# Batch boundary: second head's keys by two exchanging transfers, layer norm's passes on ScalarE spread over steps, latents between value products

**Profiler page.** The page is one execution under the profiler, slowest core; times in us unless marked ns, Lnnn a source line. Parts: engine busy times, 40 slices in busy tenths (PEclk is TensorE's granted clock), DMA queues, the critical chain, the costliest instruction groups (busy, mean ns, idle before and its releaser), DMA issues.

```text
span 1270.5 us, 18841 instructions
## 1 busy us (share of the span) xinstructions
PE 1173.9 (92%) x5680; PEld 799.8 (63%) x5680; DVE 1020.7 (80%) x1382; ACT 696.1 (55%) x1582; POOL 692.0 (54%) x510
## 2 busy tenths in 40 slices
PE   6889999999999999999999999999767999999995
PEld 4655565556556556556655655656436888888885
DVE  2689999899899989989998998999634666766664
ACT  2466565565656566566666666665433545445552
POOL 1355566665756666575666557657414344444354
PEclk8899999999999999999999999999977999999998
DMA  6178687778868777787887788688861011111010
GB/s 261 28 189 188 147 200 184 191 183 199 197 164 203 188 183 182 193 200 170 200 191 181 175 199 201 166 191 190 201 179 67 17 47 36 50 50 35 31 34 34
DMA packets 107406, 188.16 MB, mean 148 GB/s; under 512 B 29800, under 2 KB 67056, under 8 KB 106736
## 3 DMA queue, kind: packets, MB, share of 16 engines
q1 hardware_dynamic: 107376, 187.80, 60.2%
HBM read 44.06 MB, written 9.44 MB: 42 GB/s over the span
## 4 chain that ended last, share of the span: by engine, by line
PE 43%; DVE 15%; SPq 11%; issue 11%; POOL 11%; ACT 4%; DMA 3%; POOLq 0%; DVEq 0%; ACTq 0%
SPq L328 10%; PE u_bank L478 7%; DVE arena L946 4%; PE s_bank L617 4%; PE s_bank L619 4%; PE s_bank L618 4%; PE q_bank L448 3%; PE s_bank L514 3%; PE s_bank L516 3%; PE s_bank L515 3%; DVE neg_max L994 3%; POOL q_lo L1215 2%; PE q_bank L430 2%; POOL roped L1220 2%; DVE rot L931 2%
## 5 line engine op out<-in xcount | busy, mean ns | idle before, releaser
L776 ACT ACTIVATE arena<-s_bank,neg_max 128x512 f32<-128x512 f32 x512 | 347.1, 684 | 237.4 <-DVE neg_max L994 234.5
L994 DVE TENSOR_REDUCE neg_max<-s_bank 128x2 f32<-128x1024 f32 x256 | 307.0, 1199 | 37.8 <-PE s_bank L516 37.1
L946 DVE STREAM_TRANSPOSE arena<-arena 128x1024 f32<-128x1024 f32 x256 | 315.3, 1232 | 12.7 <-ACT arena L776 9.8
L478 PE MATMUL u_bank<-arena,v_lat 128*64 128x512 f32 x1024 | 250.4, 611 | 11.6 <-DMA arena<-arena 11.5
L1215 POOL TENSOR_TENSOR q_lo<-roped,q_hi 128x512 fp32r<-128x512 f32 x128 | 167.1, 1305 | 170.1 <-ACT q_hi L739 170.1
L514 PE MATMUL s_bank<-k_hi,q_hi 128*128 128x512 f32 x512 | 214.2, 418 | 12.0 <-ACT arena L776 8.9
L516 PE MATMUL s_bank<-k_hi,q_lo 128*128 128x512 f32 x512 | 202.1, 395 | 0.0
L515 PE MATMUL s_bank<-k_lo,q_hi 128*128 128x512 f32 x512 | 202.0, 394 | 0.0
L1254 POOL TENSOR_TENSOR u_lo<-arena,u_hi 128x512 fp32r<-128x512 f32 x64 | 89.2, 1394 | 167.7 <-ACT u_hi L839 166.9
L448 PE MATMUL q_bank<-cq,wq_split 128*128 128x512 f32 x384 | 132.0, 425 | 28.2 <-DVE rot L931 11.1
L478 PEld LDWEIGHTS u_bank<-arena,v_lat 128*64 128x64 f32 x1024 | 62.9, 137 | 134.2 <-issue 116.2
(11 more groups left out here) (147 smaller groups left out, 2152.6 us busy)
## 6 DMA issues: line engine op xcount, KB each, us to landing
arena<-arena SPq DMA_DIRECT2D x1024, 128.0 KB, 2.4
inv_b<-inv_scratch SPq DMA_DIRECT2D x128, 128.0 KB, 3.4
x_t<-in_xT SPq DMA_DIRECT2D x8, 512.0 KB, 5.6
x_b<-in_x SPq DMA_DIRECT2D x8, 512.0 KB, 6.0
x_scratch<-z SPq DMA_DIRECT2D x8, 512.0 KB, 3.9
x_t<-x_scratch SPq DMA_DIRECT2D x8, 512.0 KB, 4.0
x_b<-x_scratch SPq DMA_DIRECT2D x8, 512.0 KB, 3.2
out<-z SPq DMA_DIRECT2D x8, 512.0 KB, 3.2
```

What stands on the lines that cost most here:

```text
L478: mm = pe.matmul(u_bank[64 * h:64 * h + 64, :], v_lat[:, kt], rhs, start=(kt == 0), stop=(kt == TT - 1))
L776: e = act.activation(probs[:, k % 2, m * SEQ:(m + 1) * SEQ], s_bank[k % 2][:, m], ACT.Exp, bias=neg_max[:, S.buf, j:j + 1], accum_out=sums ...
L946: dve.transpose(rows[:, k // 2, 8 * (k % 2):8 * (k % 2) + 8], probs[:, k % 2].rearrange("p (a g c) -> p a g c", a=8, g=4)).then_inc(turned ...
L994: dve.tensor_reduce(neg_max[:, S.buf, 2 * k:2 * k + 2], s_bank[k % 2][:], AX.X, ALU.max, negate=True).then_inc(rowmax[k], 1)
```

**Timings so far.**

| what | value |
|---|---|
| time, median of 3 | 1271.43 us |
| profiled execution: its time / its span | 1272.29 / 1270.5 us |
| attention half: first to last start of the score matmuls (L514) | 31.8 to 907.5 us |
| busy: PE / DVE / ACT / POOL | 92% / 80% / 55% / 54% |
| first row maximum of the step of pair 6 / 7 | 777.62 / 795.37 us |
| the same of pair 0 / 1 / 2 / 3 / 4 / 5 of the next batch | 809.81 / 821.86 / 834.34 / 846.83 / 861.34 / 873.39 us |
| the same of pair 5 / 6 one batch earlier | 763.96 / 777.62 us |

**Task.**

```python
# attention, per batch of 512 rows
q = (x @ wq_a_w + wq_a_b) @ wq_b_w + wq_b_b            # 16 heads, 128 plain + 64 rotary columns
ckv = x @ wkv_a_w + wkv_a_b                            # 64 latent + 64 rotary columns, shared by all heads
kv = (compressed_kv @ wkv_b_w + wkv_b_b)               # keys and values of each head out of the latents
scores = einsum('bqhd,bkhd->bhqk', qf, kf) / sqrt(128)
probs = softmax(scores); out = einsum('bhqk,bkhd->bqhd', probs, v)
x = layernorm(x + out @ wo_w + wo_b)                   # (x - mean) / sqrt(var + 1e-5)
x = layernorm(x + ffn(x))
```

**Change tried.** The second head's keys are no longer computed: ScalarE starts two transfers that copy rows 0 to 63 of the first head's high and low keys to rows 64 to 127 of the second head's, and the reverse. The copy of the transposed value latents goes from VectorE to ScalarE. The layer norm's statistics are made in two halves in two steps, the power moves into the middle of GpSimd's query work one step earlier than before, and the two wide passes of GpSimd become four activations of ScalarE with a scale and a shift, a step after that; VectorE makes the shift. In the step of pair 6, TensorE does all four value products before the first latent projection, which before stood after two of them; the query product of the first half moves behind the first two value products.

```diff
-        k_hi = sb("k_hi", [P, 2, SEQ], F32R)
-        k_lo = sb("k_lo", [P, 2, SEQ], F32R)
+        k_split = sb("k_split", [P, 2, 2, SEQ], F32R)
+        k_hi, k_lo = k_split[:, :, 0], k_split[:, :, 1]
...
# TensorE
                         if S.pair == 0:
-                            pe.wait_ge(k_lo_set[1], S.b1)
+                            pe.wait_ge(k_swapped, S.count("swapped", S.b * 32 + 32))
...
                     if k == 2:
-                        if latents is not None:
-                            query(Q, 1)
                         if T is not None:
                             values_of(T, 0)
                             values_of(T, 1)
-                        if Q is not None and latents is None:
+                        if Q is not None:
                             query(Q, 1)
+                        if latents is not None:
+                            values_of(T, 2)
+                            values_of(T, 3)
                         if latents is not None:
 
                             pe.wait_ge(q_evac[1], Q.n2)
                             latent(0, q_bank, latents)
                     if k == 3:
-                        if T is not None:
+                        if T is not None and latents is None:
                             values_of(T, 2)
                             values_of(T, 3)
...
# ScalarE
+            def key_swapped(V):
+                act.wait_ge(k_lo_set, V.b1)
+                for to in (slice(0, RANK), slice(RANK, P)):
+                    src = slice(RANK, P) if to.start == 0 else slice(0, RANK)
+                    act.dma_start(k_split[to, 1].rearrange("p s q -> p (s q)").bitcast(F32),
+                                  k_split[src, 0].rearrange("p s q -> p (s q)").bitcast(F32)).then_inc(k_swapped, 16)
+
+            def values_out(V):
+                act.wait_ge(v_turned, V.b1)
+                act.copy(v_next[:], q_bank[:].rearrange("p (k r) -> p k r", k=TT)[:, :, ROPE:P]).then_inc(v_next_set, 1)
...
+            def normalise_rows(M):
+                act.wait_ge(shift_set, M.b1)
+                for q in range(TT):
+                    last = act.activation(z[:, q], z[:, q], ACT.Identity, bias=shift[:, q:q + 1], scale=rstd[:, q:q + 1])
+                last.then_inc(x1_set, 1)
...
                         if U is not None:
                             u_high(U)
+                        if M is not None and M.pair == PAIRS - 1:
+                            normalise_rows(M)
...
                             act.wait_ge(scores[3], S.n1)
-                            key_high(values, 1)
+                            key_swapped(values)
                     if k == 3:
+                        if values is not None:
+                            values_out(values)
                         if Q is not None:
                             query_high(Q, 1)
...
# VectorE
+            def shifts(M):
+                dve.wait_ge(rstd_set, dve.snap(2 * M.b + 2))
+                dve.scalar_tensor_tensor(out=shift[:], in0=mv[:, :, 0], scalar=-1.0, in1=rstd[:], op0=ALU.mult,
+                                         op1=ALU.mult).then_inc(shift_set, 1)
...
+                        if N is not None and N.pair == PAIRS - 1:
+                            some_stats(N, 2)
+                        if M is not None and M.pair == PAIRS - 1:
+                            shifts(M)
...
                         if values is not None:
-                            key_low(values, 0)
-                        if O is not None and O.pair == PAIRS - 1:
-                            all_stats(O)
+                            key_low(values)
+                        if N is not None and N.pair == PAIRS - 1:
+                            all_means(N)
...
                         if O is not None and O.pair == PAIRS - 1:
-                            all_means(O)
+                            some_stats(O, 0)
                         if latents is not None:
                             key(latents, q_bank)
-                        if values is not None:
-                            key_low(values, 1)
-                            values_out(q_bank, values)
...
# GpSimd
                 query_low(Q, 0)
+                if N is not None and N.pair == PAIRS - 1:
+                    pool.wait_ge(var_set, pool.snap(N.b + 1))
+                    pool.tensor_tensor(rstd[:], var_e[:], minus_half[:], ALU.pow).then_inc(rstd_set, 2)
+                    pool.wait_ge(rstd_set, pool.snap(2 * N.b + 2))
...
-                if N is not None and N.pair == PAIRS - 1:
-                    normalise_rows(N.b)
```

More of the change, by code:

```diff
@@ L104, in program @@
         minus_half = sb("minus_half", [P, TT])
+        shift = sb("shift", [P, TT])
         lat = sb("lat", [P, SEQ])
         cq = sb("cq", [P, SEQ], F32R)
-        k_hi = sb("k_hi", [P, 2, SEQ], F32R)
-        k_lo = sb("k_lo", [P, 2, SEQ], F32R)
+        k_split = sb("k_split", [P, 2, 2, SEQ], F32R)
+        k_hi, k_lo = k_split[:, :, 0], k_split[:, :, 1]
         v_lat = sb("v_lat", [P, TT, RANK])
@@ L182, in program @@
         k_read, k_full = sem("k_read"), sem("k_full")
-        k_hi_set, k_lo_set = sems("k_hi_set", 2), sems("k_lo_set", 2)
+        k_hi_set, k_lo_set, k_swapped = sem("k_hi_set"), sem("k_lo_set"), sem("k_swapped")
         v_next_set, v_set = sem("v_next_set"), sem("v_set")
@@ L190, in program @@
             sem("stats_set"), sem("mv_set"), sem("var_set"), sem("rstd_set"), sem("x1_set"))
-        x1_stored = sem("x1_stored")
+        x1_stored, shift_set = sem("x1_stored"), sem("shift_set")
         qproj = sems("qproj", 3)
@@ L276, in run @@
             def run(items, n, q=True, latents=None, values=None):
-                at = [items.get(n - k) for k in (-1, 0, 1, 2, 3, 4, 5)]
+                at = [items.get(n - k) for k in (-1, 0, 1, 2, 3, 4, 5, 6)]
                 step(at[1], at[0] if q else None, *at[2:], latents=latents, values=values)
-            first = {p: Item(eng, 0, p) for p in range(6)}
-            for n in range(5):
+            first = {p: Item(eng, 0, p) for p in range(7)}
+            for n in range(6):
                 run(first, n)
@@ L286, in batch @@
                     nb = eng.snap(b + 1)
-                    items |= {PAIRS + p: Item(eng, nb, p) for p in range(6)}
-                for n in range(5, PAIRS):
+                    items |= {PAIRS + p: Item(eng, nb, p) for p in range(7)}
+                for n in range(6, PAIRS):
                     run(items, n, more or n < PAIRS - 1, items[PAIRS] if more and n == PAIRS - 2 else None,
@@ L291, in batch @@
                 if more:
-                    for n in range(PAIRS, PAIRS + 5):
+                    for n in range(PAIRS, PAIRS + 6):
                         run(items, n)
@@ L494, in project, with step @@
                 mm.then_inc(o_done, 1)
-            def step(S, Q, R, T, U, O, N, latents=None, values=None):
+            def step(S, Q, R, T, U, O, N, M, latents=None, values=None):
                 for k in range(BLOCKS):
@@ L501, in step @@
                         if S.pair == 0:
-                            pe.wait_ge(k_lo_set[0], S.b1)
+                            pe.wait_ge(k_lo_set, S.b1)
                     if k == 2:
@@ L739, in query_high, with key_high @@
                 act.copy(q_hi[:, Q.buf, h], roped[:, h]).then_inc(q_hi_set[h], 1)
-            def key_high(V, h):
+            def key_high(V):
                 act.wait_ge(k_full, V.b1)
[L743 to L747, removed]
+                act.activation(k_hi[:, 0], k_rope[:], ACT.Identity, scale=SCALE).then_inc(k_hi_set, 1)
+            def key_swapped(V):
[7 more added lines that the diff above has]
+                act.copy(v_next[:], q_bank[:].rearrange("p (k r) -> p k r", k=TT)[:, :, ROPE:P]).then_inc(v_next_set, 1)
             def values_in(T):
@@ L781, in step @@
                             u_high(U)
+                        if M is not None and M.pair == PAIRS - 1:
+                            normalise_rows(M)
                     if k == 1 and values is not None:
                         act.wait_ge(scores[1], S.n1)
-                        key_high(values, 0)
+                        key_high(values)
                     if k == 2:
@@ L803, in _ @@
             query_high(first, 0)
-            key_high(first, 0)
+            key_high(first)
             query_high(first, 1)
-            key_high(first, 1)
+            key_swapped(first)
             items = walk(act, step)
@@ L912, in key, with key_low @@
                 dve.tensor_tensor(k_rope[0:ROPE], k_rope[0:ROPE], lat[0:ROPE], ALU.add).then_inc(k_full, 1)
[L914 to L921, removed]
+            def key_low(V):
+                dve.wait_ge(k_hi_set, V.b1)
+                dve.scalar_tensor_tensor(out=k_lo[:, 0], in0=k_rope[:], scalar=SCALE, in1=k_hi[:, 0].bitcast(F32),
+                                         op0=ALU.mult, op1=ALU.subtract).then_inc(k_lo_set, 1)
             def values_out(src, V):
@@ L975, in residual, with some_stats @@
```

(26 more changed lines are left out.)

**Forecast.** VectorE was taken to set the pace, with TensorE close behind; 3.4 us at each of seven boundaries made 24 us, less some 3 us for crowding and waits, giving 1250 us, between 1240 and 1263.

**Outcome.** Faster: a run takes 1.4% less time than it did.

The changed kernel takes 1252.35 us, the median of 4 executions (1252.25 to 1254.82), against 1270.89 us for the kernel before in the same comparison; the ratio is 0.9856 with a 95% interval of 0.9837 to 0.9875. It is 18.5 us faster, and 1252.35 lies in the range given, 2.4 us above the predicted time.

The account below looks back on a forecast made before the run.

Parts of the forecast that it names:

- the range given: Whole kernel: expected 1250 us, between 1240 and 1263, with a chance of 0.88 for faster by over 0.3%.
- 24 us from seven boundaries: Steps at each boundary: keys and values, layer norm and latents sum to 3.4 us at each of seven.
- Keys at the boundary: Step of pair 7: VectorE loses two half-height passes and the copy, 1.46 and 0.42 us; counted 1.6 us.
- just in time: Second head's scores of pair 0: the two 256 KB transfers were estimated to land in 4 to 5 us.
- Crowding: Whole kernel: some 3 us off for transfers crowding the probabilities' own and for TensorE waits that come up behind.
- Layer norm: Boundary steps: 1.2 us where GpSimd's passes held up step 5, plus 0.6 us from spreading the statistics.
- Spreading the statistics: Layer norm: the 1.36 us of statistics stay on VectorE but use the next step's idle time, 0.6 us.
- The step of pair 5: This 13.66 us step, where VectorE idles 1.49 us behind GpSimd's passes, was to gain 1.2 us.
- Latents: Step of pair 6: a longer first wait and the vanished second wait of VectorE were counted as 0.
- VectorE's wait for the first latent product: Step of pair 6: this wait of 1.20 us was to grow by about 0.5 us.
- the later wait of 0.56 us: Step of pair 6: VectorE's wait for the second latent product was to go.

**Why the prediction was right, and where its terms were off.**

**The main cause.** The kernel became 18.5 us faster because work was taken off VectorE and GpSimd. Moving the layer norm's two wide passes from GpSimd to ScalarE and spreading its statistics over two steps is worth 7.8 us: with that part put back alone the kernel took 1260.2 us in place of 1252.35. Copying the second head's keys by two transfers (the exchange) in place of computing them, with the value latents copied by ScalarE, is worth 6.0 us: with that part put back alone it took 1258.4 us. The order of the latents is worth nothing beside the other two: put back alone, 1252.3 us. The prediction was 24 us from seven boundaries less 3 us, 1250 us. The time agrees, but not as the sum had it, and that it came within 2.4 us is in part luck: where 21 us were to come from the boundaries they gave 10.4 us, and the start of the kernel gave 4.6 and the part behind the attention half 2.5, neither of which was in the sum.

**Keys at the boundary: forecast 1.6 us each, measured 0.3.** The step that lost two half-height passes and a copy did shrink, from 14.44 to 12.52 us. The next one grew from 12.06 to 13.70. The term of the prediction that was mis-sized is the price of the exchange's traffic. The transfers were to land just in time for their own reader, and that was right: they landed 3.4 and 4.9 us after their issue, the second about 0.1 us before the second head's scores. But they move 512 KB while the SyncE queue moves the probabilities, and these became late: their 16 issues took 11.4 to 12.0 us in place of 10.1, and TensorE stood 1.1 to 1.3 us at each boundary before the value products. With 4 of the 64 rows exchanged and all else the same, the issues took 10.2 to 10.4 us, the wait was gone and the step was 12.37 us, so that the two steps together saved 1.6 us, the number forecast. Crowding was in the sum with some 3 us for the whole kernel, together with other waits; by the step's length it took 7 x 1.33 = 9.3 us. It could cost that much because the shorter step had thinned the slack: before, the probabilities landed 2.7 us ahead of the value products, with the small exchange 0.3 us. With 4.3 us by the medians, the same run leaves open how much of this a whole kernel gets back. The Trainium skill, "DMA: Bandwidth & Descriptors", section "Issuing engines are not separate DMA queues", says that transfers started by different engines run on the same 16 DMA engines and interleave. The trace agrees: two transfers on ScalarE's queue lengthened the issues on SyncE's by 1.3 to 1.9 us.

**The start of the kernel: not forecast, measured 4.6 us.** The prediction counted boundaries only. In the first step nothing overlaps the making of the keys: VectorE stood idle 4.46 us for the second head's high keys, made the low ones, and only then took the first row maximum, at 37.97 us; TensorE stood idle 3.36 us for the copy of the value latents behind them. With the exchange it takes it at 34.27, and the second step begins at 49.72 in place of 54.36 us. With the keys' part put back alone it began at 54.40 us again. Three more kernels with the same work at their start began it between 48.6 and 49.9 us, so the size is known to about 1 us. This is 4.7 of the 6.0 us that the part is worth; at the boundaries the exchange gives 0.2 to 0.3 us each.

**Layer norm: forecast 1.8 us for each boundary, measured 1.24.** The mechanism was right: the steps of pairs 3, 4 and 5 went from 40.45 to 39.21 us, and VectorE's idle time of 1.49 us before the last transpose of the step of pair 5 went with GpSimd's passes. With the layer norm's part put back alone the three steps took 40.3 us again. Spreading the statistics gave the 0.6 us forecast (pairs 3 and 4 together 26.79 to 26.18 us). The step of pair 5 was mis-sized: it was to fall by 1.2 us and fell by 0.63, to 13.03. An undisturbed step is 12.45 us. Two costs of the new places stand in the trace: the power (1.0 us) now lies in the middle of GpSimd's query work and delays the low queries, for which TensorE waited 0.3 to 0.4 us at each boundary, 2.5 us in all; and the four activations took 2.08 us in a gap of about 2, so that the next exponentials began 6.3 us after the step's start, where they begin 5.2 after it in the undisturbed step of pair 0 before. How the 0.6 us divides between them wasn't tried.

**Latents: forecast 0, measured 0.** TensorE now does all four value products before the first latent projection. VectorE's wait for the first latent product grew from 1.20 to 2.46 us (2.0 to 2.9 over the seven boundaries), more than the 0.5 forecast, and the later wait of 0.56 us was gone, as forecast; besides, the addition that follows took 0.68 us in place of 1.29. The step stayed at 17.8 us.

**What stays open.** The 2.5 us behind the attention half belong to no part that was tried: the stretch took 362.1 us before and 359.7 after, and 358.0, 358.3 and 361.2 us in the kernels with the keys, the latents and the layer norm put back. The one-by-one worths, 13.8 us, don't add up to 18.5. Beside the old layer norm the new order of the latents took 1260.2 us and the old one 1263.6; that may be a part of the gap, but against the kernel before, as it ran beside each, the two are not clear of each other.

**What to carry to other kernels.**

When compute is replaced by a transfer, ask not only whether the transfer lands in time, but whose transfers run in those microseconds and how much slack their reader has: here 512 KB on a second queue made the first one's sixteen issues 1.3 to 1.9 us longer and took back 1.3 of the 1.9 us that the shorter step gave. A shorter step also brings every reader nearer to its data, so the slack has to be taken from the new timetable and not from the old one. Look for a change's worth where nothing overlaps, at the start and the end of a pipeline, as well as in the steady part: a pass that is half hidden in the loop stood in full before the first step. And a small operation that is moved into the middle of a chain of dependent ones costs its wait there, even if it was taken from an engine that had been overfull elsewhere.

**What the runs showed of the hardware.**

A transfer is not free for the engine whose queue starts it. In the kernel after, two issues of 256 KB held ScalarE's list for 1.24 us, and two of 16 KB held it for 1.22 us; with four of 256 KB in a row the last two took 2.31 us, and the next exponential began at 812.84 us, right behind the last issue at 812.73. The issues on SyncE's queue stretch in the same way when another queue has traffic: sixteen of 128 KB took 10.1 us with no exchange beside them, 10.2 to 10.4 us beside an exchange of 32 KB and 11.4 to 12.0 us beside 512 KB. The landings stretch as well, from 2.4 us to some 5 us, but only for the few transfers that the exchange meets: the median over the kernel stayed at 2.4 us. So such a delay is to be looked for in the issues and landings of that one stretch.
